# Halved third search step, 128-row keys, late constants and separately signalled loads in a two-layer transformer kernel

### What is the reference?

```python
# layer 0 attention
scores = jnp.einsum('bqhd,bkhd->bhqk', q, k) / jnp.sqrt(jnp.float32(HD))
mask = (i >= j) & (i - j < WIN)
attn = jax.nn.softmax(jnp.where(mask, scores, -jnp.inf), axis=-1)
...
# layer 1 attention, 16 heads of 8, TOPK = 64
attn = jnp.einsum('bhqd,bhkd->bhqk', q, k) / math.sqrt(DK)
dense = jnp.einsum('bhqk,bhkd->bhqd', jax.nn.softmax(attn, axis=-1), v)
_, idx = jax.lax.top_k(attn, TOPK)
keep = jnp.zeros((M, T), bool).at[jnp.arange(M)[:, None], idx.reshape(M, TOPK)].set(True)
attn_sp = jnp.where(keep, attn, jnp.float32(-1000000000.0))
sparse = jnp.einsum('bhqk,bhkd->bhqd', jax.nn.softmax(attn_sp, axis=-1), v)
out = gate * dense + (1.0 - gate) * sparse
...
x = x + alpha * (jax.nn.gelu(_layernorm(x, ln2_g, ln2_b) @ w1 + b1, approximate=False) @ w2 + b2)
...
# layer 1 experts
routed = routed + h * w_se[:, e:e + 1] @ w2[e].T
```

### Which lines change?

The slope of the third step is halved; it acts where the first two counts lie on the same side of the target (elsewhere a secant is used). Only the identity matrix is made in the first block; the other constants are made by POOL inside `window_project`. The keys of each head half get their own 128-row buffer with the other 64 rows zeroed, and score matmuls contract 128 rows. The loads of `mlp1`, `route_groups` and `experts1` get separate semaphores, and the expert weights of `experts1` are issued in `route_groups`.

```diff
-SLOPE = 1.0 / (16.0 * AIM * AIM)
+SLOPE = 0.5 / (16.0 * AIM * AIM)
@@ constants: DVE memsets of six tensors, 19 further selections and 4 casts leave the block
             pool.wait_ge(ones_ready, 1)
+            pool.affine_select(out=c["ident"][:], in_=c["ident"][:], compare_op=ALU.is_equal, fill=0.0, base=0,
+                               pattern=[[-1, P]], channel_multiplier=1).then_inc(picked, 1)
@@ window_project
+            then(pool.memset(c["halfdiag"][:], 1.0))
+            pick(c["halfdiag"][:, 0:64], [[0, 64]], 63, -1, ALU.is_ge, 0.0)
+            pick(c["halfdiag"][:, 64:128], [[0, 64]], -64, 1, ALU.is_ge, 0.0)
+            pool.sem_inc(halves, 1)
...
             invert(NB - 1)
+            dve.tensor_copy(c["identb"][:], c["ident"][:])
+            dve.wait_ge(picked, 1)
+            dve.tensor_copy(c["maskb"][:, 0], c["maskf"][:, 0])
...
@@ window_attend
-        k_t = [sb(f"w_k{b}", [P, 2, 3, WIN0]) for b in range(2)]
+        k_t = [[sb(f"w_k{b}{half}", [P, 2, 3, WIN0]) for half in range(2)] for b in range(2)]
...
-                if not early:
+                if not early and S_AGO[UN * b + u] < LOOK:
                     pe.wait_ge(p_ready, k - S_AGO[UN * b + u] + 1)
...
-                                         q_t[b][r, ch, rows], k_t[b][r, ch // 4, 0:(3 - blk):(2 - blk)],
+                                         q_t[b][:, ch, rows], k_t[b][u % 2][:, ch // 4, 0:(3 - blk):(2 - blk)],
...
+            for b in range(2):
+                for half in range(2):
+                    other = slice((1 - half) * HD0, (2 - half) * HD0)
+                    dve.memset(k_t[b][half][other].rearrange("p c g j -> p (c g j)"), 0.0).then_inc(cleared, 1)
@@ mlp1
-            pe.wait_ge(loaded, 80)
+            pe.wait_ge(w1_in, 16)
...
+                if b == 0:
+                    pe.wait_ge(w2_in, 16)
@@ route_groups
+            sp.dma_start(w1["wi"][:], ap["w_in"]).then_inc(w1["up_in"], 16)
+            sp.dma_start(w1["wo"][:], ap["w_o"]).then_inc(w1["down_in"], 16)
+            sp.dma_start(w1["w2"][:], ap["w_e"]).then_inc(w1["down_in"], 16)
@@ experts1
-            pe.wait_ge(loaded, 48)
+            pe.wait_ge(up_in, 16)
...
+                if b == 0:
+                    pe.wait_ge(down_in, 32)
```

More of the change, by code:

```diff
@@ L78, in _ @@
             dve.memset(c["ident"][:], 1.0)
[L79 to L83, removed]
-            dve.memset(c["powm"][:], -0.5).then_inc(ones_ready, 1)
[L85 to L88, removed]
@@ L89, in _ @@
-            dve.tensor_copy(c["strictb"][:], c["strict"][:])
+            dve.memset(c["powm"][:], -0.5).then_inc(ones_ready, 1)
         @block.gpsimd
         def _(pool):
[L93 to L102, removed]
@@ L104, in _ @@
-            pool.wait_ge(ones_ready, 1)
[L105 to L118, removed]
@@ L121, in _ @@
[L121 to L128, removed]
@@ L129, in _ @@
-            pool.wait_ge(done, steps[0])
-            pool.sem_inc(picked, 1)
+            pool.wait_ge(ones_ready, 1)
+            pool.affine_select(out=c["ident"][:], in_=c["ident"][:], compare_op=ALU.is_equal, fill=0.0, base=0,
+                               pattern=[[-1, P]], channel_multiplier=1).then_inc(picked, 1)
+            pool.wait_ge(picked, 1)
 def norm_tokens(nc, c, sem, tag, src, dst, dst_t, psum, gain=None, shift=None, load=None):
@@ L214, in window_project @@
     v_ready, v_moved = sem("p_vready"), sem("p_vmoved")
+    done, halves, picked = sem("const_step"), sem("const_halves"), sem("const_rest")
     with ExitStack() as ctx:
@@ L236, in _, with then, pick @@
                 sp.dma_start(kw[rows], ap["k_norm"]).then_inc(loaded, 16)
+        @block.gpsimd
+        def _(pool):
+            steps = [0]
+            def then(ins):
+                steps[0] += 1
+                ins.then_inc(done, 1)
+                pool.wait_ge(done, steps[0])
+            def pick(t, pattern, base, mult, op, fill):
+                then(pool.affine_select(out=t, in_=t, compare_op=op, fill=fill, base=base, pattern=pattern,
+                                        channel_multiplier=mult))
+            then(pool.memset(c["halfdiag"][:], 1.0))
+            pick(c["halfdiag"][:, 0:64], [[0, 64]], 63, -1, ALU.is_ge, 0.0)
+            pick(c["halfdiag"][:, 64:128], [[0, 64]], -64, 1, ALU.is_ge, 0.0)
+            pool.sem_inc(halves, 1)
+            then(pool.memset(c["sel8"][:], 1.0))
+            then(pool.memset(c["strict"][:], 1.0))
+            then(pool.memset(c["sumsel"][:].rearrange("p a b -> p (a b)"), 1.0))
+            then(pool.memset(c["maskf"][:].rearrange("p a b s -> p (a b s)"), 0.0))
+            pick(c["sel8"][:], [[-8, H1]], 0, 1, ALU.is_ge, 0.0)
+            pick(c["sel8"][:], [[8, H1]], 7, -1, ALU.is_ge, 0.0)
+            pick(c["strict"][:], [[1, P]], -1, -1, ALU.is_ge, 0.0)
+            for k in range(2):
+                v = c["sumsel"][:, k]
+                pick(v[0:64], [[-1, 9]], -32 * k, 1, ALU.is_equal, 0.0)
+                pick(v[64:128], [[-1, 9]], -32 * k, 1, ALU.is_equal, 0.0)
+            for n in range(2):
+                m = c["maskf"][:, n].rearrange("p a s -> p (a s)")[:, 0:2 * P].rearrange("p (a g j) -> p a g j", a=2, g=2)
+                for blk in range(2):
+                    rows = slice(blk * WIN0, (blk + 1) * WIN0)
+                    pick(m[rows, :, blk], [[0, 2], [-1, WIN0]], 0, 1, ALU.is_ge, NEG)
+                    pick(m[rows, :, 1 - blk], [[0, 2], [1, WIN0]], -1, -1, ALU.is_ge, NEG)
+                if n == 0:
+                    pick(m[0:WIN0, :, 1], [[0, 2], [0, WIN0]], -1, 0, ALU.is_ge, NEG)
+            pool.sem_inc(picked, 1)
         @block.tensor
@@ L337, in _ @@
             flat = sel[:].rearrange("p a h -> p (a h)")
+            dve.wait_ge(halves, 1)
             dve.tensor_copy(flat[:, 0::HEADS + 2], c["halfdiag"][:, 0:1].to_broadcast([P, NC]))
@@ L375, in _ @@
             invert(NB - 1)
+            dve.tensor_copy(c["identb"][:], c["ident"][:])
+            dve.wait_ge(picked, 1)
+            dve.tensor_copy(c["maskb"][:, 0], c["maskf"][:, 0])
+            dve.tensor_copy(c["maskb"][:, 1], c["maskf"][:, 1])
+            dve.tensor_copy(c["strictb"][:], c["strict"][:])
             scale(NB - 1)
@@ L384, in window_attend @@
     UN, LOOK, RING = 8, 3, 4
-    loaded, staged, piece = sem("w_loaded"), sem("w_staged"), sem("w_piece")
+    loaded, staged, piece, cleared = sem("w_loaded"), sem("w_staged"), sem("w_piece"), sem("w_cleared")
     s_ready, m_ready, nb_ready, p_ready = sem("w_scores"), sem("w_max"), sem("w_nbias"), sem("w_probs")
@@ L430, in stage @@
                 pool.tensor_copy(q_t[b][:], w["q"][:, :, ds(n * P, P)])
[L431 to L440, removed]
+                pool.tensor_copy(v_two[b][:], w["v"][:, ds(n, 1)].rearrange("p a d -> p (a d)")).then_inc(piece, 1)
+                for half, rows in enumerate((lower, upper)):
+                    pool.wait_ge(piece, half + 1)
+                    k = k_t[b][half][rows]
+                    pool.tensor_copy(k[:, :, 0:2].rearrange("p c g j -> p c (g j)"), w["k"][rows, :, ds(n * P + WIN0, P)])
+                    pool.tensor_copy(k[:, :, 2], w["k"][rows, :, ds(n * P, WIN0)])
+                    if half == 0:
+                        last = pool.tensor_copy(v_one[b][rows], w["v"][rows, ds(n, 1)].rearrange("p a d -> p (a d)"))
+                    elif first:
+                        last = pool.memset(v_one[b][rows], 0.0)
+                    else:
+                        last = pool.tensor_copy(v_one[b][rows], w["v"][rows, ds(n - 1, 1)].rearrange("p a d -> p (a d)"))
+                    last.then_inc(piece, 1)
                 pool.wait_ge(piece, 3)
                 pool.sem_clear(piece)
-                pool.tensor_copy(v_two[b][:], w["v"][:, ds(n, 1)].rearrange("p a d -> p (a d)")).then_inc(staged, 1)
+                pool.sem_inc(staged, 1)
             stage(0, 0)
@@ L456, in scores @@
             def scores(k, u, b, early, first_tile):
-                if not early:
+                if not early and S_AGO[UN * b + u] < LOOK:
                     pe.wait_ge(p_ready, k - S_AGO[UN * b + u] + 1)
                 o = ps_s(b, u)
-                r = slice((u % 2) * HD0, (u % 2 + 1) * HD0)
                 pe.matmul(o, c["identb"][:],
@@ L539, in _ @@
             pe.wait_ge(loaded, 16)
+            pe.wait_ge(cleared, 4)
             pe.wait_ge(staged, 1)
@@ L1848, in mlp1 @@
     CH = HID1 // P
-    loaded, up, hid, down, read, step = sem("m_loaded"), sem("m_up"), sem("m_hid"), sem("m_down"), sem("m_read"), sem("m_step")
+    w1_in, b1_in, w2_in, rest_in = sem("m_w1in"), sem("m_b1in"), sem("m_w2in"), sem("m_restin")
+    up, hid, down, read, step = sem("m_up"), sem("m_hid"), sem("m_down"), sem("m_read"), sem("m_step")
     with ExitStack() as ctx:
@@ L1860, in _ @@
         def _(sp):
[L1861 to L1864, removed]
+            sp.dma_start(w1[:], ap["w1"]).then_inc(w1_in, 16)
+            sp.dma_start(b1[:], ap["b1"]).then_inc(b1_in, 16)
```

(40 more changed lines are left out.)

### Where does the old version spend its time?

How to read it: one execution, slowest core, us unless ns; L and a number is a source line. 1 busy time by engine, 2 the same in 40 slices (tenths; PEclk the granted TensorE clock), 3 DMA queues, 4 the chain that set the end, 5 groups by cost and what they waited for, 6 DMA issues and landing times. The chain is left out here.

```text
span 3737.6 us, 57123 instructions
## 1 busy us (share of the span) xinstructions
PE 3030.9 (81%) x15333; PEld 1254.9 (34%) x15554; DVE 2781.3 (74%) x6999; ACT 2424.2 (65%) x3507; POOL 1183.8 (32%) x3750
## 2 busy tenths in 40 slices
PE   6999799867777777777777777119999999999879
PEld 1577444332222222222222222003333333333354
DVE  3466555649999999999999999786666666666516
ACT  2466222249999999999999999105555555555420
POOL 0111000037777777777777777100000000000000
PEclk9799899969999999999999999559999999999889
DMA  0000100036000000000000000000000000000000
GB/s 20 7 1 0 51 1 0 0 86 206 22 1 1 0 0 0 0 0 0 0 0 0 0 0 1 0 24 11 20 10 19 10 19 10 19 10 10 13 19 12
DMA packets 25683, 56.59 MB, mean 15 GB/s; under 512 B 5800, under 2 KB 13528, under 8 KB 25416
## 3 DMA queue, kind: packets, MB, share of 16 engines
q1 hardware_dynamic: 25544, 55.12, 5.2%
HBM read 34.20 MB, written 14.02 MB: 13 GB/s over the span
## 5 line engine op out<-in xcount | busy, mean ns | idle before, releaser
L1782 DVE SCALAR_TENSOR_TENSOR b_em<-banks,b_e 128x512 f32<-128x512 f32 x1024 | 650.4, 683 | 331.9 <-ACT b_e L1713 195.4
L1270 DVE MAX8 f_cand<-banks 128x8 f32<-128x256 f32 x2048 | 761.4, 416 | 90.7 <-PE banks L1152 82.8
L1713 ACT ACTIVATE b_e<-banks 128x512 f32<-128x512 f32 x1024 | 536.8, 605 | 443.7 <-PE banks L1618 344.4
L1262 DVE TENSOR_SCALAR_CACHE_REDUCE f_s<-banks 128x2048 f32<-128x2048 f32 x256 | 580.9, 2269 | 16.9 <-PE banks L1152 16.9
L1152 PE MATMUL banks<-f_k,f_q 128*128 (+1 forms) x2003 | 555.7, 422 | 27.3 <-DMA f_k<-parts_k 14.3
L1169 PE MATMUL banks<-f_ones,f_reject 128*128 128x512 bf16 x1016 | 375.4, 387 | 205.5 <-DVE f_cand L1270 194.1
L1212 ACT ACTIVATE f_unused<-f_s,nt 128x2048 bf16<-128x2048 f32 x256 | 508.8, 1988 | 18.2 <-DVE f_s L1262 18.1
L1226 ACT ACTIVATE f_s<-f_s,nt 128x2048 bf16<-128x2048 f32 x256 | 508.9, 1988 | 3.6 <-POOL nt L1407 3.6
L1220 ACT ACTIVATE f_unused<-f_s,f_b1s 128x2048 bf16<-128x2048 f32 x256 | 508.9, 1988 | 3.2 <-POOL f_b1s L1389 3.2
L1641 PE MATMUL banks<-b_e,b_v 128*32 128x512 f32 x2048 | 490.6, 598 | 0.0
L1642 PE MATMUL banks<-b_em,b_v 128*32 128x512 f32 x2048 | 490.6, 598 | 0.0
(11 more groups left out here) (377 smaller groups left out, 4525.0 us busy)
## 6 DMA issues: line engine op xcount, KB each, us to landing
b_km<-stacks_k SPq DMA_DIRECT2D x16, 288.0 KB
b_q<-stacks_q SPq DMA_DIRECT2D x16, 288.0 KB
b_kt<-stacks_k SPq DMA_DIRECT2D x16, 288.0 KB
f_q<-parts_q SPq DMA_DIRECT2D x27, 128.0 KB
f_k<-parts_k SPq DMA_DIRECT2D x27, 128.0 KB
stacks_q<-f_q SPq DMA_DIRECT2D x3, 1152.0 KB
stacks_k<-f_k SPq DMA_DIRECT2D x3, 1152.0 KB
f_q<-f_q SPq DMA_DIRECT2D x3, 896.0 KB
```

What stands on the lines that cost most here:

```text
L1262: dve.tensor_scalar(s[t % RING][:], ps[:, 0:NB].rearrange("p a k -> p (a k)"), 1.0, None, ALU.mult, ALU.max, accum_out=mx_all[:, t:t + 1]) ...
L1270: dve.max(cand[t % 2][:, 8 * n:8 * n + 8], ps[:, NB + n // 2, (n % 2) * PART:(n % 2 + 1) * PART]).then_inc(near_read, 1)
L1713: act.activation(e[j % KEPT][:], ps[:, M_BANK[j % BATCH]], ACT.Exp).then_inc(exp_done, 1)
L1782: dve.scalar_tensor_tensor(out=em[j % KEPT][:], in0=ps[:, T_BANK[j % BATCH]], scalar=0.0, in1=e[j % KEPT][:], op0=ALU.is_ge, op1=ALU.mult) ...
```

### How long did it take before?

| what | value |
|---|---|
| median of 3 runs | 3736.61 us (3735.43 to 3740.03) |
| profiled execution, its own time | 3739.32 us |
| span in the profile | 3737.6 us |
| PE busy | 3030.9 us (81%) |
| DVE busy | 2781.3 us (74%) |
| ACT busy | 2424.2 us (65%) |
| POOL busy | 1183.8 us (32%) |
| mean granted TensorE clock | 0.921 |

### What was predicted before the run?

Blocks close on all engines, so gains add, with PE the limit in the windowed attention: 7, 17 and 10 us make 34, one flagged tile fewer 46; 3736.6 - 34 - 46 = 3656 us, between 3560 and 3752.

### Faster or slower?

The kernel now needs 3.8% less time.

The changed kernel takes 3594.55 us (median of 4 runs, 3591.48 to 3595.84) beside 3738.14 us before: a ratio of 0.9615, 95% interval 0.9599 to 0.9632. The profiled execution has a span of 3594.1 us, 143.5 us shorter than before, at a mean granted clock of 0.937.

What follows compares the result with a forecast made beforehand.

Steps and rivals of the forecast that it cites:

- The price of a flagged tile: Loop of the far rows: each tile ranked again costs 46.1 us, with everything else idle.
- The number of flagged tiles: Far rows: halved step most likely leaves one tile fewer than three, 46 us off; none gives 3564 us, five 3795 us.
- At full clock I expect nothing: Windowed attention: 128-row matmuls stream as many columns as 64-row ones, so no gain at full clock.
- The clock: Windowed attention: fuller array may raise the clock earlier; at best 46 us at half clock shrink to 26, half taken, 10 us.
- The start: First block: DVE's 6.9 us wait for POOL's constants before the first token load shrinks to one selection, 7 us off.
- The last stages: Experts' whole 13.7 us weight wait goes, about half the MLP's 7.3 us load wait stays; together 17 us off.

### Why the prediction's sum missed and its direction and range held

The main cause of the 143.5 us is the number of tiles ranked again: the halved step leaves one flagged tile where three were, and each costs 46.1 us in which little but VectorE works (busy for 41.0 us of them, TensorE for 1.9 us). The slope alone, put into the kernel before, gave 89.8 us. The second cause is the 128-row score matmuls in the windowed attention: with the old attention put back, the changed kernel took 28.7 us more, 29.1 us in the stage itself. The earlier first load and the earlier weight loads have no run of their own; the traces give them 7.8 and 10.7 us.

- **The price of a flagged tile** was read as 46.1 us from the starts of the first maxima. It held: 92.4 us for two tiles in the trace, and eight tiles at slope zero were 46.1 us apart.
- **The number of flagged tiles** was taken as two, "one tile fewer", since no row of the profile decides it. It was one. This is the largest miss, 46 us of the 61 between 3656 and 3594.6 us. The forecast of a gain rested for 46 of its 80 us on this guess, and the range held because it was drawn to cover anything from none to three flagged tiles. Why half a step suits these rows better was not measured; the runs show only the counts 8, 1 and 3 at zero, half and full slope, on one set of inputs.
- **"At full clock I expect nothing" from 128-row matmuls** failed. The matmuls do take alike, 0.66 us for eight of 128 rows and 128 columns beside 0.65 for eight of 64 rows and 128 columns, but a gap of 0.17 us ahead of the next group was gone. With only the first two tiles padded, the stage lost 10.0 us, about 0.09 us for each of the 109 units of 128 (eight to a tile) whose scores went back to 64 rows. That is less than the 0.20 us that the unit in the timeline gained, as weight loads now wait more for VectorE and ScalarE (3.9 us between 200 and 300 us, where it was 1.2). In the timelines the gap stood between 64*64 and 128*64 matmuls and not between two groups of 128*64, and at each change of shape the next load starts 0.07 us before the modelled end of the last matmul, between two groups of 128*64 0.28 us before it; what makes it was not shown.
- **The clock**, that it would be back at 1.00 earlier in the attention, was taken at half of a bound of 20 us, 10 us. The 46 us of that bound are the stretch at 0.50 in the trace before, 131.5 to 177.6 us, and the 26 are 46 times 76/136, the matmuls started in 10 us at 0.50 and at 1.00; that half of it would come no row or run shows. With 64 rows in the first two tiles alone the stage lost 18.8 us, nearly all of the bound; the gaps of these two tiles are in it. A stage that began with 64-row score matmuls stayed at 0.50 for 46 us though PE was busy in all of it; begun with 128-row matmuls it was at 1.00 after 5 us. Padding or not padding the first two tiles alone switched between the two. The 46 us (45 to 46 from the stage's start) ended, in all four profiles of kernels that began with 64 rows, during the first output projection, a run of 16 matmuls of 128*128; what in it raised the clock was not tested. A busy share of 100% in the profile's rows did not bring the clock back here: from 160 to 170 us PE was busy for 10.00 us of 10.00, at 0.50.
- **The start** was put at 7 us, and was 7.8 us to the first projection matmul. The constants that are now made under the projection cost nothing that can be seen there: from its first matmul to the attention it took 99.4 us where it was 98.8, and between 98.2 and 99.4 us in all seven profiles. At the entry of the attention PE waits 4.3 us for POOL's staging instead of 3.9 us for a load.
- **The last stages** were put at 17 us and gave 10.7 us (1.1 to the MLP's first matmul and 9.6 from there to the experts'). That the whole wait of 13.7 us ahead of the experts would go was the error. It began with 5.1 us in which VectorE finished the routing, and only 8.3 us of the rest were the load. These 8.3 us went; 5.4 us stay, 5.1 us of them VectorE's routing again, as the block closes only when it is done, and 0.3 us from its end to the first weight load of the experts. Of the MLP's 7.3 us 4.8 us stay instead of the half, and the routing's own wait went from 3.9 to 2.6 us, which the sum had left out.
- A further 3.8 us lie between the attention and the far rows. That stretch took between 1980.3 and 1984.9 us in the seven profiles, in kernels that share its code but for the slope, so no cause in the change is shown for them.

### What carries over to other kernels?

Where a loop's length depends on data, price one pass from the trace and then get the number of passes by running the constant alone; no profile of another constant tells it, and three lengths gave 8, 1 and 3 passes. A matmul that contracts half the rows need not be the cheaper one (0.65 us for eight here, beside 0.66): when its neighbours use all of them, look for the idle gap ahead of the next weight load (0.17 us here) and at the granted clock (0.50 for 46 us here) before believing "100% busy". When a load is moved ahead of its block, count on the load's share of the wait (8.3 of 13.7 us here): look in the timeline for what the other engines still do in it.

### What did the runs show of the hardware that was not expected?

A 46 us stretch in which PE counted as fully busy kept a granted clock of 0.50 when its score matmuls used 64 rows; the same work with 128 rows, half of them zeros, was at 1.00 after 5 us and started 146 matmuls in 10 us instead of 77. Once at 1.00, the 64-row matmuls held it: 1.00 in all stretches from 130 to 340 us in the kernel that padded only the first two tiles. The stretch at 0.50 ended, in all four profiles of kernels that began so, during the first run of 16 matmuls of 128*128. Going from 64*64 to 128*64 matmuls left the weight loads idle for 0.17 us, 8.4 us in 49 such steps between 200 and 300 us that waited for no data.
